# Rotary rotation of the first two pairs of each layer multiplied out of PSUM, the second product exchanged by DMA, group outputs moved to the second chunk

## The chip, the cores and the metric

One Trainium2 chip, all 8 cores, one launch. Each core handles one half of one sequence (640 token places with the overlap). The metric is the device time of the slowest core, in microseconds (us).

## The reference

The input goes through a layer norm and then two branches that are added to it: a grouped attention block with MLP (group branch, 16 heads of 8, window 32), and a two-layer transformer with windowed attention (8 heads of 64, window 64). The change acts on the rotation of the queries and keys of the second branch:

```python
def _layer(x, wqkv, qs, ksc, wo, lg, lb, w1, b1, w2, b2):
    h = shift_token(x)
    q, k, v = jnp.split(h @ wqkv, 3, axis=-1)
    q = l2norm(q) * qs
    k = l2norm(k) * ksc
    q, k = rotary_xpos(q, k)
    o = local_attention(q, k, v)
    x = x + o @ wo
    ...
def rotary_xpos(q, k):
    q = q * cos * scale + rotate_half(q) * sin * scale
    k = k * cos / scale + rotate_half(k) * sin / scale
def rotate_half(x):
    x1, x2 = jnp.split(x, 2, axis=-1)
    return jnp.concatenate([-x2, x1], axis=-1)
...
x = x + _L0_attn_ref(xn, ...) + _L0_ffn_ref(xn, ...)
```

## The kernel before

The rows of the 640 places are held in two chunks (3 and 2 tiles of 128). Per layer and chunk, PE makes eight tiles of queries and keys (features on the partitions) into a ring of four PSUM banks. For each tile ScalarE copies the scaled product to `both[..., 0, ...]` and its square to `sq`, which drains the bank. For each pair of tiles SyncE then exchanges the rows of each rotation pair (even and odd partitions) by two DMAs into `both[..., 1, ...]`; VectorE multiplies both halves with the tables (`times_tables`) and adds them into `qk` (`rotated`), which frees the buffer of that pair for a pair four later. All engines run their programs in the order written and meet in semaphores, so each place in the order of VectorE and PE counts. Sums of squares, floored and turned, give the norms, in small VectorE steps between the pairs; after them come the values, the spreading of the norms and the window scores. The output products of the group branch (`a_output` on PE, `group_output` on VectorE) are fitted in the first part of layer 1, and PE waits for both group outputs before `values(0)` of layer 1.

Of the kernel before, what the change touches and what calls it, by code (L numbers as in the profile page):

```python
# [23 lines left out]
P = 128  # L24
# [37 lines left out]

AHEAD = 2

STAGES = [("a_proj", 8)]
for _l in range(LAYERS):
    STAGES += [(f"qk{_l}0", B_QK if _l == 0 else B_QK - AHEAD)]
# [16 lines left out]


SCORES_WARM = 5
ROPE_WARM, ROPE_TILES = 1, 8
OUT_WARM, SPREAD_WARM = 6, 1
MLP_WARM, CENTRE_WARM, WINDOW_WARM = (2, 3), 2, 4
A_HIDDEN_BANK = (6, 6, 6, 6, 5, 7, (USE0["wo0"] + 1) % RING, (USE0["wo0"] + 2) % RING)  # L90

# [10 lines left out]
def qk_tile(k):  # L102

    return (k + 4) % B_QK


def values_use(l, t):
# [86 lines left out]
def program(nc, x, first, group, turns, fold, late, wb, tabs, cbf, out):  # L194
    ctx = ExitStack()
    with ctx:
# [3 lines left out]
        def sem(name):  # L200
            return ctx.enter_context(nc.semaphore(name))
# [22 lines left out]
        def doubled(mask, windows, repeat):  # L224
# [83 lines left out]
        tok_norm, row_norm = sem("tokens_normed_twice"), sem("tokens_normed")  # L308
        mm_full = sem("product_ready")
        drained = [sem(f"bank{b}_drained") for b in range(RING)]  # L310
        raw_rdy, prod_rdy, sum_rdy, turned = (sem(n) for n in (
            "raw_copied", "rotary_products", "group_sums_rotated", "rows_rotated"))
        a_centred = sem("group_sum_centred")
# [53 lines left out]
        def rows_pair(l, c, k):  # L367

            return (l * CHUNKS + c) * B_QK // 2 + k // 2

        def side_n(l, c, k):
            return (l * CHUNKS + c) * 4 + k

# [31 lines left out]
        with nc.Block() as block:  # L405

            @block.sync
            def _(sp):
                for c, tt in enumerate(CHUNK_TILES):
                    sp.dma_start(x_tok[:, tt[0]:tt[-1] + 1, :], x[:, tt[0]:tt[-1] + 1, :]).then_inc(x_in[c], 16)  # L410
                sp.dma_start(group_s[:, :], group).then_inc(group_in, 16)
                sp.wait_ge(group_in, 16)
                for dst, src, signal in (
                        (cbf_s[:, :], cbf, mask_in), (wb_s[:, 0, :], wb[:, 0, :], wb0_in),
                        (tab_s[:, 0:4, :], tabs, tab_b_in), (fold_s[:, :], fold, fold_in),
                        (late_s[:, :], late, late_in), (wb_s[:, 1, :], wb[:, 1, :], wb1_in)):
                    sp.dma_start(dst, src).then_inc(signal, 16)


                for two in range(LAYERS * CHUNKS * B_QK // 2):  # L420
                    jb, slot = 2 * two, 2 * two % RAWS
                    l, c, k = jb // (CHUNKS * B_QK), jb // B_QK % CHUNKS, jb % B_QK
                    w = width(bc(l, c, k))
                    sp.wait_ge(raw_rdy, jb + 2)
                    for r in range(2):
                        sp.dma_start(both[r::2, slot // 2, 1, :, 0:w], both[1 - r::2, slot // 2, 0, :, 0:w])\
                          .then_inc(rot_rdy[slot // 2], 16)
                    if c == CHUNKS - 1 and k == B_QK - 2:
                        if l:
                            sp.wait_ge(win_heads, on(l, 0))  # L430
                        for cc, tt in enumerate(CHUNK_TILES):
                            t0, t1 = tt[0], tt[-1] + 1
                            for t in tt:
                                taken(sp, values_use(l, t))
                            u0, u1 = max(t0, 1), min(t1, TILES - 1)
                            sp.dma_start(vS[64:128, u0:t1, :], vB[0:64, u0:t1, :]).then_inc(v_shifted[cc], 16)
                            sp.dma_start(vS[0:64, t0 + 1:u1 + 1, :], vB[64:128, t0:u1, :]).then_inc(v_shifted[cc], 16)
                for c, tt in enumerate(CHUNK_TILES):
                    sp.wait_ge(out_rdy, c + 1)
                    t0, t1 = max(tt[0], 1), tt[-1] + 1  # L440
                    if c == 0:
                        sp.dma_start(out[0:P - START, :], x_tok[START:P, 0, :]).then_inc(out_done, 16)
                    sp.dma_start(out[t0 * P - START:t1 * P - START, :].rearrange("(t p) d -> p t d", p=P),
                                 x_tok[:, t0:t1, :]).then_inc(out_done, 16)
                sp.wait_ge(out_done, 16 * (CHUNKS + 1))
# [59 lines left out]
            def _(pe):  # L505
# [405 lines left out]
                for l in range(LAYERS):  # L911
# [20 lines left out]
                    if l:  # L932
                        pe.wait_ge(shift_rdy, l * 4 + 1)
                        for k in range(AHEAD, B_QK):
                            query_key(l, 0, k)
                            if k == 3:
                                a_output(0)
                            if k == B_QK - 1:
                                a_output(1)
                            if k == 5:  # L940
                                sum_squares(l, 0, 0)
                        pe.wait_ge(shift_rdy, l * 4 + 2)
                    for k in range(B_QK):
                        if l or k >= 2:
                            query_key(l, 1, k)
                        if l and k == 0:
                            sum_squares(l, 0, 1)
                        if k == 4:
                            turn_sums(l, 0)
                        if l == 0 and k < ROPE_TILES:  # L950
                            keep_warm(ROPE_WARM, bank[:, 5, 0:CH])
                    if l == 0:
                        keep_warm(OUT_WARM, bank[:, 5, :])
                        group_out()
# [116 lines left out]
            def _(act):  # L1071
# [19 lines left out]
                def raw_tile(l, c, k):  # L1091

                    i, jb, w = qk_use(l, c, k), pair(l, c, k) - 4, width(bc(l, c, k))
                    act.wait_ge(mm_full, i + 1)
                    if jb >= RAWS:
                        act.wait_ge(turned, (jb - RAWS) // 2 + 1)
                    g = V_L + l * VL_N + VL_QS + qk_tile(k) // 4
                    act.activation(both[:, jb % RAWS // 2, 0, jb % 2, 0:w], bank[:, i % RING, 0:w], ACT.Identity,  # L1098
                                   scale=vec_s[:, g:g + 1]).then_inc(raw_rdy, 1)
                    if jb >= SQUARES:  # L1100
                        act.wait_ge(ss_done, (jb - SQUARES) // 4 + 1)
                    act.activation(sq[:, jb % SQUARES, 0:w], bank[:, i % RING, 0:w], ACT.Square).then_inc(drained[i % RING], 1)  # L1102
# [234 lines left out]
            def _(dve):  # L1337
# [8 lines left out]
                def group_rotate(c, k):  # L1346
# [3 lines left out]
                    for n, b in enumerate((V_BQ, V_BQR) if k else (V_BK, V_BKR)):  # L1350
                        dve.wait_ge(mm_full, i + n + 1)
                        dve.scalar_tensor_tensor(both[:, c, n, k, 0:w], bank[:, (i + n) % RING, 0:w], vec_s[:, b:b + 1],
                                                 tab_s[:, 4 + n, s], ALU.add, ALU.mult).then_inc(drained[(i + n) % RING], 1)

                def times_tables(l, q):

                    c, k = q * 2 // B_QK, q * 2 % B_QK
                    n, s, r = rows_pair(l, c, k), bc(l, c, k), 2 if k < 4 else 0
                    w = width(s)
                    z = both[:, n % (RAWS // 2), :, :, 0:w]  # L1360
                    dve.wait_ge(rot_rdy[n % (RAWS // 2)], 32 * (n // (RAWS // 2) + 1))
                    dve.tensor_tensor(z, z, tab_s[:, r:r + 2, s].unsqueeze(2).to_broadcast([P, 2, 2, w]),  # L1362
                                      ALU.mult).then_inc(prod_rdy, 1)

                def rotated(l, q):

                    c, k = q * 2 // B_QK, q * 2 % B_QK
                    n, s = rows_pair(l, c, k), bc(l, c, k)
                    t, w = qk_tile(k), width(s)
                    if l and q == 0:  # L1370
                        dve.wait_ge(win_scored, on(l, 0))
                    dve.wait_ge(prod_rdy, n + 1)
                    dve.tensor_tensor(qk[:, t:t + 2, s], both[:, n % (RAWS // 2), 0, :, 0:w],  # L1373
                                      both[:, n % (RAWS // 2), 1, :, 0:w], ALU.add).then_inc(turned, 1)

# [208 lines left out]
                for l in range(LAYERS):  # L1584
# [41 lines left out]
                        dve.tensor_tensor(z, bank[:, 4 + 2 * (k % 2), 0:width(s)], z, ALU.mult).then_inc(side_free, 1)  # L1626

                    if l == 0:
                        even(1)
                    def norm_steps(c, steps_):  # L1630

                        for n in steps_:
                            norms(c, n)

                    for q in range(B_QK):
                        times_tables(l, q)
                        if l == 0 and q == 0:
                            even(2)
                        if q == 5 and l == 0:
                            group_sum()  # L1640
# [3 lines left out]
                            norm_steps(0, (3, 4))  # L1644
                        elif q == 7:
                            norm_steps(0, (6,))
                        if q:
                            rotated(l, q - 1)
                        if q == 5:
                            norm_steps(0, (2,))  # L1650
# [2 lines left out]
                            floor_sums(1)  # L1653
                        if q == 7 and l == 0:
                            group_biases()
                        if q == 1 + l:
                            floor_sums(0)
                        if l and q in (1, 3):
                            group_output(q // 2)
                    norm_steps(1, (0, 1, 2))  # L1660
                    rotated(l, B_QK - 1)
                    norm_steps(1, range(3, NORM_STEPS))
# [57 lines left out]
                    if l == 0:  # L1720
                        mlp_sum(0)
                    gated(1, 2)
                    if l:
                        dve.wait_ge(branches_met, CHUNKS)
                        mlp_sum(0)
# [167 lines left out]
```

## Time and profile before

| | before |
|---|---|
| median of 3 runs | 181.51 us (181.46 to 182.84) |
| the profiled execution's own time | 180.48 us |
| its span (slowest core, of 177.1 to 178.7) | 178.7 us |
| PE busy | 159.6 us (89%) |
| VectorE (DVE) busy | 125.1 us (70%) |
| ScalarE (ACT) busy | 113.8 us (64%) |
| chain that ended last, by engine | PE 51%, DVE 28%, ACT 9%, DMA 6% |
| L1362 `times_tables`, 16 times | 22.2 us busy, 1387 ns each; 6.3 us idle before them, for DMA both<-both |
| L1098 raw copies, 32 times | 16.4 us busy, 513 ns each; 8.6 us idle before them |
| L1373 `rotated`, 16 times | 12.3 us busy, 768 ns each |

The time is that of the launch, the span that of the profiled instructions on one core, so the time is a little longer. The granted clock of PE is full in every slice of the profile. Busy shares are means over the whole span. The chain of waits goes through the rotation in both layers: between 38 and 49 us in layer 0 and between 112 and 134 us in layer 1.

### The profile page before, as it was taken

What the parts mean: (1) busy time and instruction counts of PE and PEld (TensorE: products, weight loads), DVE (VectorE), ACT (ScalarE), POOL (GpSimd) and SP (SyncE); (2) the same over time, 40 slices, a digit from 0 to 9 for tenths busy, and PEclk for the clock granted to TensorE, in tenths of its full rate; (3) what the DMA queues carried; (4) which work ended last, traced back from release to release, by engine and by line L of the source; (5) the groups of instructions that cost most, each with busy time, mean ns of one, the idle gap of its engine ahead of it and who ended that gap; (6) DMA issues with size and microseconds to landing.
All of it is one profiled execution on the core that took longest, in us unless ns stands there. A gap on an engine that the chain in (4) does not pass through costs nothing.

```text
span 178.7 us, 4125 instructions; the slowest of 8 cores (177.1 to 178.7 us)
## 1 busy us (share of the span) xinstructions
PE 159.6 (89%) x1593; PEld 106.5 (60%) x1593; DVE 125.1 (70%) x272; ACT 113.8 (64%) x310; POOL 20.4 (11%) x32
## 2 busy tenths in 40 slices
PE   0599989999989999999899989988889988798992
PEld 0368667665555446567896658654224756686781
DVE  1847797437999958999626562879997899553353
ACT  2614766996585636989645688646551899945830
POOL 6024592000000000023100000000000022200000
PEclk9999999999999999999999999999999999999999
DMA  6499980025223071000000002332344000000002
GB/s 140 114 264 322 318 286 6 6 96 205 86 72 105 0 192 47 4 0 4 2 4 0 2 0 73 130 107 104 117 119 116 4 2 4 0 6 0 0 4 59
DMA packets 7039, 13.92 MB, mean 78 GB/s; under 512 B 848, under 2 KB 5332, under 8 KB 6636
## 3 DMA queue, kind: packets, MB, share of 16 engines
q1 hardware_dynamic: 6840, 13.50, 24.8%
q8 instruction: 13, 0.21, 0.5%
q10 hardware_dynamic: 180, 0.15, 0.3%
q14 instruction: 6, 0.05, 0.1%
HBM read 6.44 MB, written 0.26 MB: 38 GB/s over the span
## 4 chain that ended last, share of the span: by engine, by line
PE 51%; DVE 28%; ACT 9%; DMA 6%; issue 4%; SPq 1%; POOL 1%; ACTq 0%; DVEq 0%
PE bank L516 13%; DVE both L1362 6%; PE bank L1006 6%; PE bank L859 5%; DMA both<-both 4%; DVE qk L1373 4%; DVE negb L1453 3%; PE bank L804 3%; PE bank L763 3%; PE bank L780 3%; PE bank L510 2%; ACT a_prob L1172 2%; PE bank L634 2%; ACT both L1098 2%; DMA x_tok<-x 2%
## 5 line engine op out<-in xcount | busy, mean ns | idle before, releaser
L1362 DVE TENSOR_TENSOR both<-both,tab_s 128x1024 f32<-128x1024 f32 (+2 forms) x16 | 22.2, 1387 | 6.3 <-DMA both<-both 6.3
L1172 ACT ACTIVATE a_prob<-bank,negb,inv_norm 128x128 f32<-128x128 f32 x40 | 17.9, 471 | 8.3 <-DVE negb L1450 7.2
L1098 ACT ACTIVATE both<-bank,first_s 128x256 f32<-128x256 f32 (+2 forms) x32 | 16.4, 513 | 8.6 <-PE bank L516 4.4
L516 PE MATMUL bank<-hT,wb_s 128*128 128x256 f32 (+2 forms) x64 | 19.9, 426 | 1.1 <-DVE hT L1514 0.7
L502 POOL TENSOR_TENSOR a_prob<-a_prob,recb 128x512 f32<-128x512 f32 x6 | 6.2, 1039 | 120.0 <-DVE recb L1482 120.0
L516 PEld LDWEIGHTS bank<-hT,wb_s 128*128 128x128 f32 x64 | 11.0, 189 | 6.4 <-issue 1.7
L1102 ACT ACTIVATE sq<-bank 128x256 f32<-128x256 f32 (+2 forms) x32 | 13.5, 422 | 0.0
L780 PE MATMUL bank<-first_s,a_prob 128*128 128x128 f32 x72 | 11.2, 283 | 1.8 <-DVE a_prob L1470 1.2
L1179 ACT ACTIVATE a_prob<-bank,negb,inv_norm 128x128 f32<-128x128 f32 x32 | 12.8, 495 | 0.0
L1373 DVE TENSOR_TENSOR qk<-both 128x512 f32<-128x512 f32 (+2 forms) x16 | 12.3, 768 | 0.0
L1006 PE MATMUL bank<-hT,w_g 128*128 128x256 f32 (+5 forms) x48 | 12.1, 394 | 0.0
L510 PE MATMUL bank<-idle_s 128*128 128x512 bf16 (+2 forms) x41 | 11.2, 356 | 0.0
L763 PE MATMUL bank<-qk 64*64 64x128 f32 x288 | 11.0, 275 | 0.0
L763 PEld LDWEIGHTS bank<-qk 64*64 64x64 f32 x288 | 8.6, 132 | 3.9 <-issue 3.9
L516 PE MATMUL bank<-wb_s,hT 128*128 128x512 f32 x20 | 10.5, 624 | 0.0
L1453 DVE TENSOR_REDUCE negb<-bank 128x8 f32<-128x1024 f32 x8 | 9.7, 1218 | 1.0 <-PE bank L763 1.0
L1274 ACT ACTIVATE vB<-bank 128x512 f32<-128x512 f32 x10 | 5.9, 592 | 6.9 <-PE bank L516 6.8
L1006 PEld LDWEIGHTS bank<-hT,w_g 128*128 128x128 f32 (+1 forms) x48 | 8.5, 178 | 2.8 <-DVE hT L1502 0.3
L780 PEld LDWEIGHTS bank<-first_s,a_prob 128*128 128x128 f32 x72 | 7.7, 140 | 3.9 <-DVE a_prob L1470 1.9
L1694 DVE SCALAR_TENSOR_TENSOR oT<-bank,bias,sq 128x256 f32<-128x256 f32 (+5 forms) x12 | 5.8, 499 | 5.8 <-ACT sq L1314 5.7
L859 PE MATMUL bank<-oT,late_s 128*128 128x128 f32 (+2 forms) x64 | 9.2, 286 | 0.6 <-ACT oT L1198 0.6
L1198 ACT ACTIVATE oT<-bank 128x512 f32<-128x512 f32 (+1 forms) x10 | 5.9, 588 | 5.5 <-PE bank L804 5.5
(179 smaller groups left out, 341.3 us busy)
## 6 DMA issues: line engine op xcount, KB each, us to landing
both<-both SPq DMA_DIRECT2D x16, 128.0 KB, 2.1
both<-both SPq DMA_DIRECT2D x12, 160.0 KB, 2.2
wb_s<-wb SPq DMA_DIRECT2D x2, 768.0 KB, 12.7
tab_s<-tabs SPq DMA_DIRECT2D x1, 1280.0 KB, 10.4
late_s<-late SPq DMA_DIRECT2D x1, 1152.0 KB, 17.1
fold_s<-fold SPq DMA_DIRECT2D x1, 1098.0 KB, 14.3
vS<-vB SPq DMA_DIRECT2D x4, 256.0 KB, 3.1
both<-both SPq DMA_DIRECT2D x4, 192.0 KB, 2.8
```

The costliest lines, as they stand in the source:

```text
L510: pe.matmul(free, idle_s[:, 0:P], idle_s[:, 0:free.shape[1]], start=True, stop=True, skip_group_check=True)
L516: mm = pe.matmul(bank[0:m, i % RING, 0:n], lhs, rhs, start=(q == 0), stop=(q == len(parts) - 1))
L763: mm = pe.matmul(o, qk[r, h, q0:q0 + 64], qk[r, 4 + h, q0 - B_WIN:q0 + 64], start=False, stop=(h == 3), skip_group_check=True)
L780: mm = pe.transpose(turn_bank[g][:, h * P:(h + 1) * P], prob[:, t % 2, g, h, :], ident_s[:, :])
L859: mm = pe.matmul(dst[:, a - s.start:z - s.start], wob_s[:, l, f, :], oT[:, f, a:z], start=(f == 0), stop=(f == 3), skip_group_check=True)
L1006: pe.matmul(bank[0:w, hidden_place(l, c, f, part), 0:width(fc(l, c))], w1_g[:, l, o:o + w], hT[:, fc(l, c)], start=True, stop=True).then_i ...
L1098: act.activation(both[:, jb % RAWS // 2, 0, jb % 2, 0:w], bank[:, i % RING, 0:w], ACT.Identity, scale=vec_s[:, g:g + 1]).then_inc(raw_rdy, 1)
L1102: act.activation(sq[:, jb % SQUARES, 0:w], bank[:, i % RING, 0:w], ACT.Square).then_inc(drained[i % RING], 1)
L1172: ins = act.activation(prob[:, t % 2, 0, h, :], s_bank[t % 2][:, 0, h * P:(h + 1) * P], ACT.Exp, bias=negb[:, t % 2, 0, h:h + 1], scale=scale,
L1362: dve.tensor_tensor(z, z, tab_s[:, r:r + 2, s].unsqueeze(2).to_broadcast([P, 2, 2, w]), ALU.mult).then_inc(prod_rdy, 1)
L1373: dve.tensor_tensor(qk[:, t:t + 2, s], both[:, n % (RAWS // 2), 0, :, 0:w], both[:, n % (RAWS // 2), 1, :, 0:w], ALU.add).then_inc(turned, 1)
L1453: link(dve.tensor_reduce(b_, s_bank[t % 2].rearrange("p g (h k) -> p g h k", h=4), AX_X, ALU.max, negate=True))
```

## The change

In each layer, tiles 0 to 3 of the first chunk (two pairs) are no longer copied by ScalarE. VectorE reads each tile out of PSUM and multiplies it with both key tables in one instruction (`bank_products`, one per tile); ScalarE only squares it, after that. The DMA exchanges the second product instead of the raw rows, into a part of `vB` that is free then, and `rotated` subtracts it. In layer 0 the four products stand ahead of `even(1)`, and `even(2)` moves behind the multiplication of pair 2; in layer 1 the first two stand between the last gated tile of layer 0 and its last MLP sum. `floor_sums(0)` stands at pair 3 in both layers. In layer 1 `a_output` moves from the first chunk's products to the second's, and `group_output` to pair 5 and behind pair 7. The idle matmuls of the rotation are left out (8), and 4 instead of 6 precede `group_out`.

```diff
--- before.py
+++ after.py
@@ -62,6 +62,10 @@
 AHEAD = 2
+PRODUCTS = 4
+RAW_TILES = CHUNKS * B_QK - PRODUCTS
 STAGES = [("a_proj", 8)]
 for _l in range(LAYERS):
     STAGES += [(f"qk{_l}0", B_QK if _l == 0 else B_QK - AHEAD)]
@@ -84,8 +88,7 @@
 SCORES_WARM = 5
-ROPE_WARM, ROPE_TILES = 1, 8
-OUT_WARM, SPREAD_WARM = 6, 1
+OUT_WARM, SPREAD_WARM = 4, 1
 MLP_WARM, CENTRE_WARM, WINDOW_WARM = (2, 3), 2, 4
 A_HIDDEN_BANK = (6, 6, 6, 6, 5, 7, (USE0["wo0"] + 1) % RING, (USE0["wo0"] + 2) % RING)
@@ -102,6 +105,16 @@
 def qk_tile(k):
     return (k + 4) % B_QK
+def product_first(c, k):
+    return c == 0 and k < PRODUCTS
+def raw_n(l, c, k):
+    return l * RAW_TILES + c * B_QK + k - PRODUCTS
 def values_use(l, t):
@@ -308,6 +321,7 @@
         tok_norm, row_norm = sem("tokens_normed_twice"), sem("tokens_normed")
         mm_full = sem("product_ready")
         drained = [sem(f"bank{b}_drained") for b in range(RING)]
+        half_products = sem("bank_times_tables")
         raw_rdy, prod_rdy, sum_rdy, turned = (sem(n) for n in (
             "raw_copied", "rotary_products", "group_sums_rotated", "rows_rotated"))
         a_centred = sem("group_sum_centred")
@@ -368,6 +382,11 @@
             return (l * CHUNKS + c) * B_QK // 2 + k // 2
+        def swapped(l, k, w):
+            q = k // 2
+            return vB[:, :, :].rearrange("p t e -> p (t e)")[:, q * 2 * CH:(q + 1) * 2 * CH].rearrange("p (j w) -> p j w", j=2)[:, :, 0:w]
         def side_n(l, c, k):
             return (l * CHUNKS + c) * 4 + k
@@ -421,10 +440,16 @@
                     jb, slot = 2 * two, 2 * two % RAWS
                     l, c, k = jb // (CHUNKS * B_QK), jb // B_QK % CHUNKS, jb % B_QK
                     w = width(bc(l, c, k))
-                    sp.wait_ge(raw_rdy, jb + 2)
+                    if product_first(c, k):
+                        sp.wait_ge(half_products, l * PRODUCTS + k + 2)
+                        if l:
+                            sp.wait_ge(win_heads, on(l, 0))
+                        dst, src = swapped(l, k, w), both[:, slot // 2, 1, :, 0:w]
+                    else:
+                        sp.wait_ge(raw_rdy, raw_n(l, c, k) + 2)
+                        dst, src = both[:, slot // 2, 1, :, 0:w], both[:, slot // 2, 0, :, 0:w]
                     for r in range(2):
-                        sp.dma_start(both[r::2, slot // 2, 1, :, 0:w], both[1 - r::2, slot // 2, 0, :, 0:w])\
-                          .then_inc(rot_rdy[slot // 2], 16)
+                        sp.dma_start(dst[r::2], src[1 - r::2]).then_inc(rot_rdy[slot // 2], 16)
                     if c == CHUNKS - 1 and k == B_QK - 2:
                         if l:
                             sp.wait_ge(win_heads, on(l, 0))
@@ -933,10 +958,6 @@
                         pe.wait_ge(shift_rdy, l * 4 + 1)
                         for k in range(AHEAD, B_QK):
                             query_key(l, 0, k)
-                            if k == 3:
-                                a_output(0)
-                            if k == B_QK - 1:
-                                a_output(1)
                             if k == 5:
                                 sum_squares(l, 0, 0)
                         pe.wait_ge(shift_rdy, l * 4 + 2)
@@ -947,8 +968,8 @@
                             sum_squares(l, 0, 1)
                         if k == 4:
                             turn_sums(l, 0)
-                        if l == 0 and k < ROPE_TILES:
-                            keep_warm(ROPE_WARM, bank[:, 5, 0:CH])
+                        if l and k in (3, 7):
+                            a_output(k // 4)
                     if l == 0:
                         keep_warm(OUT_WARM, bank[:, 5, :])
                         group_out()
@@ -1092,11 +1113,14 @@
                     i, jb, w = qk_use(l, c, k), pair(l, c, k) - 4, width(bc(l, c, k))
                     act.wait_ge(mm_full, i + 1)
-                    if jb >= RAWS:
-                        act.wait_ge(turned, (jb - RAWS) // 2 + 1)
-                    g = V_L + l * VL_N + VL_QS + qk_tile(k) // 4
-                    act.activation(both[:, jb % RAWS // 2, 0, jb % 2, 0:w], bank[:, i % RING, 0:w], ACT.Identity,
-                                   scale=vec_s[:, g:g + 1]).then_inc(raw_rdy, 1)
+                    if product_first(c, k):
+                        act.wait_ge(half_products, l * PRODUCTS + k + 1)
+                    else:
+                        if jb >= RAWS:
+                            act.wait_ge(turned, (jb - RAWS) // 2 + 1)
+                        g = V_L + l * VL_N + VL_QS + qk_tile(k) // 4
+                        act.activation(both[:, jb % RAWS // 2, 0, jb % 2, 0:w], bank[:, i % RING, 0:w], ACT.Identity,
+                                       scale=vec_s[:, g:g + 1]).then_inc(raw_rdy, 1)
                     if jb >= SQUARES:
                         act.wait_ge(ss_done, (jb - SQUARES) // 4 + 1)
                     act.activation(sq[:, jb % SQUARES, 0:w], bank[:, i % RING, 0:w], ACT.Square).then_inc(drained[i % RING], 1)
@@ -1352,6 +1376,19 @@
                         dve.scalar_tensor_tensor(both[:, c, n, k, 0:w], bank[:, (i + n) % RING, 0:w], vec_s[:, b:b + 1],
                                                  tab_s[:, 4 + n, s], ALU.add, ALU.mult).then_inc(drained[(i + n) % RING], 1)
+                def bank_products(l, k):
+                    i, s, m = qk_use(l, 0, k), bc(l, 0, k), rows_pair(l, 0, k)
+                    w, g = width(s), V_L + l * VL_N + VL_QS + qk_tile(k) // 4
+                    dve.wait_ge(mm_full, i + 1)
+                    if l == 0:
+                        dve.wait_ge(sum_rdy, 2 * CHUNKS)
+                    else:
+                        dve.wait_ge(turned, m - RAWS // 2 + 1)
+                    dve.scalar_tensor_tensor(both[:, m % (RAWS // 2), :, k % 2, 0:w],
+                                             bank[:, i % RING, 0:w].unsqueeze(1).to_broadcast([P, 2, w]),
+                                             vec_s[:, g:g + 1], tab_s[:, 2:4, s], ALU.mult, ALU.mult).then_inc(half_products, 1)
                 def times_tables(l, q):
                     c, k = q * 2 // B_QK, q * 2 % B_QK
@@ -1369,7 +1406,12 @@
                     t, w = qk_tile(k), width(s)
                     if l and q == 0:
                         dve.wait_ge(win_scored, on(l, 0))
-                    dve.wait_ge(prod_rdy, n + 1)
+                    if product_first(c, k):
+                        dve.wait_ge(rot_rdy[n % (RAWS // 2)], 32 * (n // (RAWS // 2) + 1))
+                        dve.tensor_tensor(qk[:, t:t + 2, s], both[:, n % (RAWS // 2), 0, :, 0:w], swapped(l, k, w),
+                                          ALU.subtract).then_inc(turned, 1)
+                        return
+                    dve.wait_ge(prod_rdy, l * RAW_TILES // 2 + q - PRODUCTS // 2 + 1)
                     dve.tensor_tensor(qk[:, t:t + 2, s], both[:, n % (RAWS // 2), 0, :, 0:w],
                                       both[:, n % (RAWS // 2), 1, :, 0:w], ALU.add).then_inc(turned, 1)
@@ -1626,15 +1668,23 @@
                         dve.tensor_tensor(z, bank[:, 4 + 2 * (k % 2), 0:width(s)], z, ALU.mult).then_inc(side_free, 1)
                     if l == 0:
+                        bank_products(0, 0)
+                        bank_products(0, 1)
+                    for k in range(2, PRODUCTS):
+                        bank_products(l, k)
+                    if l == 0:
                         even(1)
                     def norm_steps(c, steps_):
                         for n in steps_:
                             norms(c, n)
-                    for q in range(B_QK):
+                    rotated(l, 0)
+                    rotated(l, 1)
+                    for q in range(2, B_QK):
                         times_tables(l, q)
-                        if l == 0 and q == 0:
+                        if l == 0 and q == 2:
                             even(2)
                         if q == 5 and l == 0:
                             group_sum()
@@ -1644,7 +1694,7 @@
                             norm_steps(0, (3, 4))
                         elif q == 7:
                             norm_steps(0, (6,))
-                        if q:
+                        if q > 2:
                             rotated(l, q - 1)
                         if q == 5:
                             norm_steps(0, (2,))
@@ -1653,10 +1703,12 @@
                             floor_sums(1)
                         if q == 7 and l == 0:
                             group_biases()
-                        if q == 1 + l:
+                        if q == 3:
                             floor_sums(0)
-                        if l and q in (1, 3):
-                            group_output(q // 2)
+                        if l and q == 5:
+                            group_output(0)
+                    if l:
+                        group_output(1)
                     norm_steps(1, (0, 1, 2))
                     rotated(l, B_QK - 1)
                     norm_steps(1, range(3, NORM_STEPS))
@@ -1720,6 +1772,9 @@
                     if l == 0:
                         mlp_sum(0)
                     gated(1, 2)
+                    if l == 0:
+                        bank_products(1, 0)
+                        bank_products(1, 1)
                     if l:
                         dve.wait_ge(branches_met, CHUNKS)
                         mlp_sum(0)
```

## Rows read from the trace of the kernel before

**Rows 1.** Timeline, VectorE, layer 1: start us, us, line, operation [idle before <-releaser]

```profile
117.99 1.49 DVE L1362 TENSOR_TENSOR both<-both,tab_s 128x1280 f32<-128x1280 f32 x1 [1.33 <-DMA both<-both]
119.40 0.82 DVE L1373 TENSOR_TENSOR qk<-both 128x640 f32<-128x640 f32 x1
...
122.74 0.48 DVE L1572 SCALAR_TENSOR_TENSOR aT<-bank,first_s,aT 128x256 f32<-128x256 f32 x1
...
130.99 0.69 DVE L1373 TENSOR_TENSOR qk<-both 128x512 f32<-128x512 f32 x1
```

**Rows 2.** Timeline, PE, layers 0 and 1

```profile
44.54 0.44 PE L681 MATMUL bank<-first_s,O_sb 128*128 128x128 f32 x2
...
52.58 1.35 PE L738 MATMUL bank<-OT,group_s 64*128 64x256 f32 x8 [0.56 <-ACT sq L1102]
...
127.17 2.84 PE L516 MATMUL bank<-wb_s,hT 128*128 128x512 f32 x6
```

**Rows 3.** Timeline, VectorE, layer 0

```profile
40.89 0.35 DVE L1409 RECIPROCAL a_rec<-bank 128x32 f32<-128x32 f32 x1
```

## The prediction

> Where the change acts, VectorE is the bound in layer 1: from the multiplication of pair 2 at 117.99, which waits 1.33 us for its exchange, it has work without a gap until the add of pair 6 ends near 131.6 [rows 1].
>
> What the change gives. In layer 1 PE no longer has a group output ahead of tiles 4 and 5, and ScalarE is rid of four copies, so I expect pair 2's exchange to land at about 116.7, 1.3 us earlier. The add of pair 1 (about 0.7 us net, 0.82 in its row) is done by then, in idle time. VectorE thus runs about 2.0 us ahead. The products themselves cost what the multiplications did and mostly fill idle time.
>
> What it costs. PE keeps its wait for both group outputs ahead of values(0), which it began at 127.17 [rows 2]. The second group output stood at 122.74 [rows 1]; now it comes after pair 6's add. With 131.6 - 2.0, and twice about 0.4 for group outputs of which one was there before, it ends near 130.1. So values(0) starts about 2.9 us later, and values, turned norms and scores follow it on PE almost without a gap: layer 1 comes out 2.0 to 2.9 us later, I say 2.4.
>
> In layer 0, even(2) moves from 40.89 [rows 3] to behind pair 2's multiplication, about 46.1, and PE's turn of its result from 44.54 to about 46.9; the sums of squares are floored later too. Earlier adds give most of that back; group_out, at 52.58 before, starts about 0.3 us later [rows 2]. Sum: 181.5 + 2.4 + 0.3 = 184.2; I take 184.0.
>
> The strongest way to the other side: exchanges of products land so early that VectorE runs 4 to 5 us ahead in layer 1, so that the late group output holds up nothing, and layer 0 gains as its two first pairs turn early; that would end at 179.5. Against it, PE's gaps grow where idle matmuls are gone, and a lower granted clock would add time.
>
> I predict 184.0 us, range 181.2 to 186.4; faster by over 1% 0.13, within 1% 0.22, slower by over 1% 0.65.

## The result and the profile after

The kernel after takes 190.1 us (median 190.09, lowest 189.96) against 181.5 us: ratio 1.047, 95% interval 1.042 to 1.051. It is slower by 8.6 us, and outside the range that was given (181.2 to 186.4).

| | before | after |
|---|---|---|
| span of the slowest core | 178.7 us (core 1) | 188.3 us (core 6) |
| span of core 6 | 178.0 us | 188.3 us |
| span of core 2 | 177.1 us | 182.5 us |
| PE / VectorE / ScalarE busy, slowest core | 159.6 / 125.1 / 113.8 us | 161.2 / 126.5 / 110.2 us |
| mean granted clock of PE, by core | 1.000 on all | 0.971 to 0.986 |

Busy times hardly moved. The time is in waits, and the granted clock is no longer full. From the page of the kernel after, core 6 (the clock in 40 slices, in tenths of full speed; then PE's products of the values, 20 matmuls in both layers):

```profile
PEclk9999999999999999999999999999569999999998
...
L541 PE MATMUL bank<-wb_s,hT 128*128 128x512 f32 x20 | 13.2, 767 | 4.5 <-DVE aT L1614 4.5
```

Before, the same group took 10.5 us, 624 ns each, with no idle time ahead of it. In this kernel L1399 is `times_tables`, L1415 `rotated`, L1614 `group_output` and L1644 the first norm step. VectorE's timeline of after, core 6, layer 1, which answers to [rows 1]:

```profile
117.62 1.49 DVE L1399 TENSOR_TENSOR both<-both,tab_s 128x1280 f32<-128x1280 f32 x1 [0.83 <-DMA both<-both]
121.30 1.49 DVE L1399 TENSOR_TENSOR both<-both,tab_s 128x1280 f32<-128x1280 f32 x1 [2.18 <-DMA both<-both]
...
132.61 0.69 DVE L1415 TENSOR_TENSOR qk<-both 128x512 f32<-128x512 f32 x1
133.22 0.48 DVE L1614 SCALAR_TENSOR_TENSOR aT<-bank,first_s,aT 128x256 f32<-128x256 f32 x1
140.34 0.19 DVE L1644 TENSOR_TENSOR nw<-inv_norm 128x32 f32<-128x32 f32 x1 [6.65 <-ACT inv_norm L1187]
```

The second group output stands directly ahead of 6.65 us in which VectorE has nothing: the next norm step needs the sums that PE turns behind three of the values, and PE had waited for that output. PE's timeline of after, core 6, answers to [rows 2]:

```profile
53.05 1.35 PE L763 MATMUL bank<-OT,group_s 64*128 64x256 f32 x8
...
107.62 1.34 PE L541 MATMUL bank<-hT,wb_s 128*128 128x320 f32 x4 [0.67 <-DVE hT L1556]
...
128.17 1.07 PE L577 MATMUL bank<-sq,fold_s 128*32 128x256 f32 x16
133.75 5.49 PE L541 MATMUL bank<-wb_s,hT 128*128 128x512 f32 x6 [4.51 <-DVE aT L1614]
```

The same places on the same core 6 in the kernel before, for a comparison core by core:

```profile
51.76 1.35 PE L738 MATMUL bank<-OT,group_s 64*128 64x256 f32 x8 [0.56 <-ACT sq L1102]
...
105.89 1.34 PE L516 MATMUL bank<-hT,wb_s 128*128 128x320 f32 x4 [0.67 <-DVE hT L1514]
...
126.45 2.84 PE L516 MATMUL bank<-wb_s,hT 128*128 128x512 f32 x6
```

Layer 1's first product comes 1.7 us later (107.62 - 105.89), the values 7.3 us later (133.75 - 126.45), so 5.6 us arise in between; the three values take 2.65 us longer (5.49 - 2.84). That is 9.95 of the 10.3 us that core 6 lost. Of the 1.7 us, 1.0 was there before the change can act. This is PE's first product of queries and keys in layer 0, core 6, before and then after; nothing ahead of it was changed:

```profile
31.61 0.81 PE L516 MATMUL bank<-hT,wb_s 128*128 128x384 f32 x2
...
32.61 0.81 PE L541 MATMUL bank<-hT,wb_s 128*128 128x384 f32 x2
```

The stretches of core 6 after (from:to, length, busy us and instructions of PE, PEld, VectorE, ScalarE, GpSimd, then PE's granted clock, DMA share, GB/s) show why the time of equal matmuls nearly doubles:

```profile
130.00:135.00 5.00, 1.25 (x2) 0.74 (x3) 3.66 (x10) 0.00 (x0) 0.00 (x0) 0.77 0.00 0
135.00:139.00 4.00, 4.00 (x5) 1.32 (x5) 0.00 (x0) 1.19 (x2) 0.00 (x0) 0.50 0.00 0
```

PE had no matmul from 129.2 us to 133.75. The mean clock of the first stretch is 0.77, so it fell inside that wait, and all of the next 4 us ran at 0.50, the lower level (1.2 of 2.4 GHz). The Trainium skill, "TensorE: Matmul & The Clock Gate", section "The HAM clock gate (the 'warmup' mystery)", says that the slow clock is the default and that activity releases it. The trace agrees: the clock was low behind the wait, and with PE at work it was back at a mean of 0.96 from 139 to 145 us.

In some runs the cores of one die have a lower clock and the time is longer, so times are compared without those runs, and the profile lines of each experiment come from a core, named each time, that was not disturbed in this way.

### The profile page after: what moved, and what is told of

Same layout as the page of the kernel before. It is cut to its first block, busy times and chain, and to the rows that moved or that the text cites. A ratio compares the mean times of both kernels' runs of the same rounds, so it can differ in the third digit from the quotient of the medians.

```text
span 188.3 us, 4107 instructions; the slowest of 8 cores (182.5 to 188.3 us)
## 1 busy us (share of the span) xinstructions
PE 161.2 (86%) x1576; PEld 107.5 (57%) x1583; DVE 126.5 (67%) x276; ACT 110.2 (59%) x302; POOL 20.4 (11%) x32
## 4 chain that ended last, share of the span: by engine, by line
PE 57%; DVE 22%; ACT 7%; DMA 6%; issue 4%; SPq 1%; POOL 1%; ACTq 0%; DVEq 0%
PE bank L541 17%; PE bank L1027 5%; DMA both<-both 4%; PE bank L884 4%; DVE negb L1495 3%; PE bank L829 3%; DVE both L1399 3%; PE bank L788 3%; PE bank L805 3%; PE bank L669 2%; PE bank L535 2%; PE bank L659 2%; ACT a_prob L1196 2%; DVE qk L1415 2%; PE bank L689 2%
## 5 line engine op out<-in xcount | busy, mean ns | idle before, releaser
L1399 DVE TENSOR_TENSOR both<-both,tab_s 128x1024 f32<-128x1024 f32 (+1 forms) x12 | 15.7, 1310 | 6.6 <-DMA both<-both 6.6
L541 PE MATMUL bank<-hT,wb_s 128*128 128x256 f32 (+2 forms) x64 | 19.2, 426 | 0.9 <-DVE hT L1556 0.7
L541 PE MATMUL bank<-wb_s,hT 128*128 128x512 f32 x20 | 13.2, 767 | 4.5 <-DVE aT L1614 4.5
L1122 ACT ACTIVATE both<-bank,first_s 128x256 f32<-128x256 f32 (+1 forms) x24 | 12.1, 506 | 5.8 <-DVE qk L1415 4.9
L1388 DVE SCALAR_TENSOR_TENSOR both<-bank,first_s,tab_s 128x768 f32<-128x768 f32 (+1 forms) x8 | 7.3, 946 | 2.6 <-PE bank L541 2.6
L541 PEld LDWEIGHTS bank<-wb_s,hT 128*128 128x128 f32 x20 | 4.1, 236 | 8.4 <-DVE aT L1614 5.0
```

The lines of the kernel that those rows point to most:

```text
L541: mm = pe.matmul(bank[0:m, i % RING, 0:n], lhs, rhs, start=(q == 0), stop=(q == len(parts) - 1))
L1388: dve.scalar_tensor_tensor(both[:, m % (RAWS // 2), :, k % 2, 0:w], bank[:, i % RING, 0:w].unsqueeze(1).to_broadcast([P, 2, w]), vec_s[:, ...
```

## The experiments

The theory after reading the two traces: what costs is the place of the second group output, since PE waits for it ahead of the values, and the wait brings the lower clock. The rival: the new rotation (products out of PSUM on VectorE, their exchanges, ScalarE's squares waiting for them) costs the time, and VectorE would be late wherever the outputs stand.

### The new rotation, group outputs back in the first chunk's part

```diff
                         for k in range(AHEAD, B_QK):
                             query_key(l, 0, k)
+                            if k == 3:
+                                a_output(0)
+                            if k == B_QK - 1:
+                                a_output(1)
...
-                        if l and k in (3, 7):
-                            a_output(k // 4)
...
-                        if l and q == 5:
-                            group_output(0)
-                    if l:
-                        group_output(1)
+                        if l and q in (2, 3):
+                            group_output(q - 2)
```

> The kernel after, with only the group outputs back in the first chunk's part of layer 1: on PE behind tiles 3 and 7, on VectorE behind the multiplications of pairs 2 and 3. Theory (the late second group output holds PE ahead of values(0), and that wait brings the lower granted clock): the 4.5 us wait of PE on L1614 is gone, the three values take 2.84 us again instead of 5.49, the clock stays at 1.00 up to the window scores, and the time is 181.5 to 184, what is left over 181.5 being layer 0's 1.3 us. Rival (the products out of PSUM and their exchanges are what costs): it stays at 187 or above.

PE's products are back at their old places; VectorE's outputs stand behind the multiplications of pairs 2 and 3, where they stood behind those of pairs 1 and 3.

Measured: ratio to before 1.005 (1.000 to 1.009), so 182.3 us. Core 5 has a span of 178.3 us, against 177.9 before. PE's timeline, core 5:

```profile
126.28 2.84 PE L541 MATMUL bank<-wb_s,hT 128*128 128x512 f32 x6
```

VectorE's timeline on the same core has the second group output 4.4 us ahead of that:

```profile
121.86 0.47 DVE L1616 SCALAR_TENSOR_TENSOR aT<-bank,first_s,aT 128x256 f32<-128x256 f32 x1
```

The values wait for nothing and start at 126.28, against 126.39 on this core before; on this core the clock is full up to 175 us. It is not on every core: in the five runs behind the 182.3 us, 29 of the 40 cores (eight in each) have a mean clock of 0.972 to 0.991, where the kernel before has 0.995 or more on all but 2 of 96, so the expected full clock held in part only. The place of the outputs is worth 190.1 - 182.3 = 7.8 us, and the new rotation 0.9 us. The rival falls. Both experiments with moved outputs move PE's product and VectorE's output together. What held PE was VectorE's: in the kernel after, core 6, PE's second product for the group branch ended at 128.24, 5 us ahead of VectorE's output at 133.22.

### The old rotation, group outputs late

```diff
                         for k in range(AHEAD, B_QK):
                             query_key(l, 0, k)
-                            if k == 3:
-                                a_output(0)
-                            if k == B_QK - 1:
-                                a_output(1)
...
+                        if l and k in (3, 7):
+                            a_output(k // 4)
...
-                        if l and q in (1, 3):
-                            group_output(q // 2)
+                        if l and q == 5:
+                            group_output(0)
+                    if l:
+                        group_output(1)
```

> The kernel before, with only the group outputs moved as in the change; the rotation and the idle matmuls stay as before. Theory (the place of the second group output is the cause): values(0) of layer 1 start at about 132.2 instead of 126.5 on the slowest core, since the add of pair 6 ended at 130.97 there and two group outputs go with it, and the values take up to 5.5 us instead of 2.84 at the lower clock: 187 to 190. Rival (the products out of PSUM and their exchanges cost the time): at most 184.

Measured: 188.0 us, ratio 1.036 (1.027 to 1.045). PE's timeline, core 4 (the slowest):

```profile
106.34 1.34 PE L516 MATMUL bank<-hT,wb_s 128*128 128x320 f32 x4 [0.67 <-DVE hT L1512]
...
131.46 5.49 PE L516 MATMUL bank<-wb_s,hT 128*128 128x512 f32 x6 [5.28 <-DVE aT L1570]
```

This move alone, in the otherwise unchanged kernel, gives 6.5 us (4.8 to 8.2 by the interval): a wait of the same kind (5.28 us), and the same slow values (5.49 us on cores 4 and 5, 4.41 to 5.14 on the others).

### The wait for the group outputs behind the values

```diff
-                    if l:
-                        pe.wait_ge(a_added, CHUNKS)
                     values(0)
...
+                    if l:
+                        pe.wait_ge(a_added, CHUNKS)
                     turn_norms(0)
```

> The kernel after, in which PE waits for the two group outputs of layer 1 only ahead of the first turn into their banks, behind values(3), and no longer ahead of values(0); VectorE's order stays. Theory (the wait's place makes the late output costly): values start at about 129.3 instead of 133.75, the small steps of the second chunk's norms follow the second group output at once, at about 133.8 instead of 140.3, and turn_norms of the second chunk comes at about 136 instead of 142.8: 183 to 184.5. Rival (VectorE as a whole is late, and the place of the wait matters little): 188 or above.

Measured: ratio 1.022 (1.009 to 1.035), so 185.4 us, with a wide interval (183.0 to 187.8), since it rests on two runs (184.75 and 186.90). Core 5, span 181.0 us, PE's timeline:

```profile
122.92 0.55 PE L585 MATMUL bank<-first_s,H_sb 128*128 128x128 f32 x3 [2.74 <-DVE H_sb L1632]
...
123.83 2.66 PE L541 MATMUL bank<-hT,wb_s 128*128 128x256 f32 x6
...
129.74 2.84 PE L541 MATMUL bank<-wb_s,hT 128*128 128x512 f32 x6
...
135.92 0.28 PE L941 MATMUL bank<-cbf_s,rsp 128*24 128x128 bf16 x2
```

The values start at 129.74 and the second chunk's norms are turned at 135.92, as the theory had it. The time is 0.9 us above the range expected, whose end lies inside the interval. One reason is seen: the clock falls behind PE's other wait (2.74 us, for the floored sums of the first chunk), and tiles 5 to 7 take 2.66 us where the filled kernel below needs 1.56. In the kernel after this core had the same (2.83 us), but core 6, from which the expectation was worked out, had not (1.56 us). So moving the wait gives back about 4.7 us (190.1 - 185.4; 2.3 to 7.1 by the interval) of the 7.8 that the late outputs cost.

### The waits filled with idle matmuls

```diff
                         if k == 4:
+                            if l:
+                                u = qk_use(l, 1, 5)
+                                bank_free(pe, u)
+                                keep_warm(8, bank[:, u % RING, :])
                             turn_sums(l, 0)
...
                     if l:
+                        u = values_use(l, 0)
+                        bank_free(pe, u)
+                        keep_warm(16, bank[:, u % RING, :])
                         pe.wait_ge(a_added, CHUNKS)
```

> The kernel after, with idle matmuls (512 columns each, bf16) in PE's two long waits of layer 1: 8 ahead of the turn of the first chunk's sums (a wait of 2.8 us), 16 ahead of the wait for the group outputs (4.5 us). Theory (of the lost time some 2.6 us are the lower granted clock, which comes of those waits): the clock stays at 1.00, the three values take 2.84 us instead of 5.49, values still start at about 133 to 134, and the time is 187 to 188. Rival (the clock falls for another reason, or it costs nothing on the slowest core): 189.5 or above.

Measured: 187.5 us, ratio 1.030 (1.023 to 1.037). PE's timeline, core 3 (the slowest):

```profile
124.63 0.55 PE L585 MATMUL bank<-first_s,H_sb 128*128 128x128 f32 x3 [0.51 <-DVE H_sb L1639]
...
125.54 1.56 PE L541 MATMUL bank<-hT,wb_s 128*128 128x256 f32 x6
...
129.76 3.63 PE L535 MATMUL bank<-idle_s 128*128 128x512 bf16 x16
134.35 2.84 PE L541 MATMUL bank<-wb_s,hT 128*128 128x512 f32 x6 [0.96 <-DVE aT L1621]
```

The values still wait for the output, but they take 2.84 us again, on all eight cores. The lower clock costs 190.1 - 187.5 = 2.6 us of the 8.6, and about 3 by the two ratios (1.047 and 1.030). This counts both waits; no run filled only one.

## Why the prediction was wrong

**The main cause.** The time went to the place of the second group output of layer 1. VectorE makes it behind the add of pair 6, and PE waits for it ahead of the values. With the new rotation kept and the outputs put back in the first chunk's part, the kernel took 182.3 us, against 190.1; with the old rotation and only the outputs moved, 188.0, against 181.5. So 6.5 to 7.8 of the 8.6 us hang on that place; of them 2.6 us are PE's lower clock behind its waits, since filling the two waits of layer 1 with idle matmuls gave 187.5 us. What was left out of the forecast is mostly two things: the lead of VectorE that did not come (2.7 us) and the lower clock (2.65 us).

**Right: the mechanism and the sign.** The prediction said that PE keeps its wait, that the output slips behind pair 6's add, and that values, norms and scores follow almost without a gap. That is what the trace shows: PE stood 4.51 us for the group output on the slowest core. The sizes were off. The forecast was 184.0 us, 186.4 at most, and the time was 190.1.

**Wrong: VectorE 2.0 us ahead.** The prediction took off the wait of 1.33 us for the exchange of pair 2 and one add of 0.7 us, and let VectorE run 2.0 us ahead up to the last add. Counted from PE's first product of layer 1 on the slowest core, pair 2's multiplication began at 11.3 us before (117.99 - 106.69) and at 10.0 after (117.62 - 107.62): the forecast 1.3 us ahead, and pair 1's add was done by then. But pair 3 took the lead away. Its multiplication began at 13.9 us before (120.61) and at 13.7 after (121.30), because its exchange came late. From the chain of waits of the kernel after, core 6 (L452 is SyncE's issue, L1399 the multiplication of pair 3, and the last line is a later exchange):

```profile
116.48 0.59 SPq L452
117.08 0.04 issue
117.12 4.15 DMA both<-both
121.27 0.02 issue
121.30 1.49 DVE both L1399
...
126.82 2.07 DMA both<-both
```

This exchange (160 KB in each of its two issues) needed 4.15 us; the chain's next one (128 KB) needed 2.07, and the page's median for 160 KB is 2.1. In the kernel before there was such a late landing too, and it was the one that pair 2 waited for. From the chain of waits of before, core 1:

```profile
114.67 3.30 DMA both<-both
117.97 0.02 issue
117.99 1.49 DVE both L1362
```

So the 1.33 us that the prediction took off came mostly of a late landing, and this did not go away but moved to the next pair. That holds on all cores: before, one exchange landed late on each, of pair 1 (cores 0, 3, 5, 6) or of pair 2 (1, 2, 4, 7); after, VectorE waited 1.4 to 2.7 us for pair 3's on all eight. Then the floor of the first chunk's sums (about 0.47 us) stood behind pair 3's multiplication instead of ahead of it, and pair 6's exchange was waited for 0.40 us. The last add began 25.0 us after PE's first product (132.61 - 107.62), against 24.3 before (130.99 - 106.69). A lead of 2.0 was forecast, a lag of 0.7 measured. This difference of 2.7 us is what the sum lacked up to the values: values(0) was forecast 2.9 us later, and layer 1 made it 5.6 us later. A run bears it out: with the old rotation and the outputs moved in the same way, the values began 25.1 us after layer 1's first product on the slowest core, and with the new rotation 26.1, where the forecast had the new one 2.0 us earlier. The error in reasoning was to carry the lead of one pair through to the last, though each following pair has an exchange of its own that can be waited for.

**Left out of the sum: the clock.** The prediction named a lower granted clock only as a risk, and tied it to the idle matmuls that were left out. By its own sum PE would stand idle for about 3 us ahead of the values, where there had been no gap, and it did not price that. Three values took 5.49 us at a granted clock of 0.50, where they had taken 2.84 us: 2.65 us, agreeing with the 2.6 us that filling the waits brought back. Core 2 shows the same from the other side. Its values ran at full clock in 2.84 us, its span is 182.5 us, and the seven others have 186.5 to 188.3. Of the 5.8 us between it and core 6, 2.65 are these values; 1.8 were there when layer 1 began (105.84 against 107.62), and for 0.7 the group output came sooner after that start.

**Under-sized: layer 0.** The prediction had the group branch's output product start 0.3 us later and took that for the whole layer. Counted from layer 0's first product of queries and keys on core 6, that product began at 20.15 us before (51.76 - 31.61) and at 20.44 after (53.05 - 32.61): the forecast 0.3. But another 0.4 us came behind it, so from first product to first product the layer took 74.28 us before and 75.01 after. The medians of the eight cores are 74.3 and 75.1, 0.8 us more. No run isolated which of layer 0's moved steps makes them. The other 1.0 us by which core 6 was late stood ahead of the change. As a whole the new rotation, with early outputs, costs 0.9 us (interval 0.1 to 1.6): layer 0 costs 0.7 to 0.8, and in layer 1 the values came 0.5 to 0.95 us sooner after the first product on the three cores that kept a full clock (0, 1 and 5).

**The way to the other side** was that VectorE would run 4 to 5 us ahead, so that the late output holds up nothing. At the last add it had no lead at all, for the reason above.

## What to carry to other kernels

A step that is moved later on one engine must be checked for who waits for it: here a 0.4 us instruction with slack of several us, in a place that looked free, became the release of PE's next stage. Where such a wait leaves PE idle for some us, price the stage behind it at the lower clock too, from a row of the same matmuls: here that was 2.6 us on top of 5. Before a wait for a transfer is taken off a sum, look whether that transfer took longer than its neighbours, here 3.30 us against 2.1 to 2.2: what made it late may only move on. A lead won at one pair of a pipeline counts only as far as the next transfer that can be late.

## What the runs showed of the hardware

The same waits of the same program met a different clock from core to core. In the kernel after, the three values that follow PE's wait for the group output were slow as a whole on cores 6 and 7 (5.49 us), in part on cores 0, 1, 3, 4 and 5 (4.20 to 4.54 us) and not at all on core 2 (2.84 us), where the clock was low only before that wait (0.79 from 120 to 125 us, 1.00 from 130 on). PE had been idle for 2.9 to 4.5 us ahead of them. So what the lower clock costs is not one number per kernel, and here the two slowest cores (188.3 and 188.1 us) are those on which the slow stretch covered all of the values.

The late exchange of pair 3 coincides with one packet of an instruction queue. DMA of core 6 in the kernel after, from 118 to 119 us (packets, MB, share of 16 engines):

```profile
q1 hardware_dynamic: 209, 0.23, 62.9%
q8 instruction: 1, 0.02, 10.3%
```

10.3% of 16 engines over 1 us is one engine for 1.65 us. In the kernel before such a packet fell in 111 to 112 us, beside an exchange of pair 1, which landed after 3.68 us. It is the same in all 48 traces (six kernels, eight cores): from 105 to 132 us each has one such packet, and it began while the exchange that took longest was under way (2.90 to 4.64 us from issue to landing). The 611 exchange issues in layer 1 that no such packet overlapped all landed after 2.04 to 2.30 us. The Trainium skill, "Runtime: NRT & Kernel Launch", section "Instruction fetch mechanics", says that each engine's instructions are refilled by DMA in blocks of 16 KiB and that the cost of crossing a block is mostly hidden. The packets here are of that size (13 in 0.21 MB). That the block held up the exchange is argued from the coincidence alone; no run isolated it, and the lateness does not follow the packet's own time (on core 5 of the kernel after, 0.92 us beside an exchange of 4.26 us).
